# Shared down product of the routers: the last 64 rows as two whole passes, and another order of the first two tiles

## The edit

The last chunk's high and low parts lie on one tile of 128 partitions: high on 0 to 63, low on 64 to 127 of `hidden_hi[:, FULL]`. The last 64 rows of the down weights are loaded twice, once on each half. One pass with the high weights then gives high times high and low times high, a second one with the low weights high times low (and low times low, which was left out before). A tile has 17 passes of 128 rows instead of 15 of 128 and three of 64. In each block the first tile's last chunk is issued behind the first three chunks of the second tile. The down weights are split in one instruction on ScalarE and one on VectorE instead of two each.

```diff
-        hidden_lo = sb("hidden_lo", [P, NF, BW], F32R)
+        hidden_lo = sb("hidden_lo", [P, FULL, BW], F32R)
...
-                        sp.dma_start(wdown[0:TAIL, FULL, :], shared_down[FULL * P:SM, :]).then_inc(down_loaded, 16)
+                        for half in (slice(0, TAIL), slice(TAIL, P)):
+                            sp.dma_start(wdown[half, FULL, :], shared_down[FULL * P:SM, :]).then_inc(down_loaded, 16)
...
                         pool.wait_ge(hidden_hi_ready, m + 1)
-                        pool.tensor_tensor(hidden_lo[0:z, f, :], h[0:z, m % 2, :], hidden_hi[0:z, f, :].bitcast(F32), ALU.subtract).then_inc(hidden_lo_ready, 1)
+                        if f == FULL or m > 0 and f == 0:
+                            pool.wait_ge(hidden_lo_ready, m)
+                            pool.sem_inc(lo_order, 1)
+                        rest = hidden_lo[:, f, :] if f < FULL else hidden_hi[TAIL:P, FULL, :]
+                        pool.tensor_tensor(rest, h[0:z, m % 2, :], hidden_hi[0:z, f, :].bitcast(F32), ALU.subtract).then_inc(hidden_lo_ready, 1)
...
-                        act.wait_ge(down_loaded, 32)
-                        act.activation(wdown_hi[:, 0:FULL, :], wdown[:, 0:FULL, :], ACT.Copy).then_inc(down_hi_ready, 1)
-                        act.activation(wdown_hi[0:TAIL, FULL, :], wdown[0:TAIL, FULL, :], ACT.Copy).then_inc(down_hi_ready, 1)
+                        act.wait_ge(down_loaded, 48)
+                        act.activation(wdown_hi[:], wdown[:, 0:NF, :], ACT.Copy).then_inc(down_hi_ready, 1)
...
                 def down(i):
-                    for t in range(BT):
+                    def chunks(t, first, last):
                         n = i * BT + t
-                        if n == 0:
-                            pe.wait_ge(down_lo_ready, 2)
-                        if n >= 2:
+                        if first == 0 and n >= 2:
                             pe.wait_ge(acc_ready, n - 1)
-                        for f in range(NF):
+                        for f in range(first, last):
                             if t == 0:
                                 pe.wait_ge(hidden_lo_ready, i * NF + f + 1)
-                            z = P if f < FULL else TAIL
-                            for hs, ws in ((hidden_hi, wdown_hi), (hidden_lo, wdown_hi), (hidden_hi, wdown_lo)):
-                                m = pe.matmul(down_banks[n % 2], hs[0:z, f, t * P:(t + 1) * P], ws[0:z, f, :],
+                            whole = ((hidden_hi, wdown_hi), (hidden_lo, wdown_hi), (hidden_hi, wdown_lo))
+                            for hs, ws in whole if f < FULL else whole[::2]:
+                                m = pe.matmul(down_banks[n % 2], hs[:, f, t * P:(t + 1) * P], ws[:, f, :],
                                               start=(f == 0 and ws is wdown_hi and hs is hidden_hi), stop=(f == NF - 1 and ws is wdown_lo))
-                        m.then_inc(down_done, 1)
+                        if last == NF:
+                            m.then_inc(down_done, 1)
+
+                    if i == 0:
+                        pe.wait_ge(down_lo_ready, 1)
+                    chunks(0, 0, FULL)
+                    chunks(1, 0, 3)
+                    chunks(0, FULL, NF)
+                    chunks(1, 3, NF)
+                    chunks(2, 0, NF)
+                    chunks(3, 0, NF)
```

More of the change, by code:

```diff
@@ L1014, in stage_router @@
         gate_ready, h_ready, hidden_hi_ready, hidden_lo_ready = sem("gate_ready"), sem("h_ready"), sem("hidden_hi_ready"), sem("hidden_lo_ready")
-        down_done, acc_ready = sem("down_done"), sem("acc_ready")
+        down_done, acc_ready, lo_order = sem("down_done"), sem("acc_ready"), sem("lo_order")
         acc_stored = [sem(f"acc_stored{i}") for i in range(2)]
@@ L1133, in silu @@
                     if m == 0:
-                        act.wait_ge(down_lo_ready, 2)
+                        act.wait_ge(down_lo_ready, 1)
                     act.wait_ge(group_done, q + 1)
@@ L1255, in _ @@
                 low_rows(0)
-                v.wait_ge(down_hi_ready, 2)
-                v.tensor_tensor(wdown_lo[:, 0:FULL, :], wdown[:, 0:FULL, :], wdown_hi[:, 0:FULL, :].bitcast(F32), ALU.subtract).then_inc(down_lo_ready, 1)
-                v.tensor_tensor(wdown_lo[0:TAIL, FULL, :], wdown[0:TAIL, FULL, :], wdown_hi[0:TAIL, FULL, :].bitcast(F32), ALU.subtract).then_inc(down_lo_ready, 1)
+                v.wait_ge(down_hi_ready, 1)
+                v.tensor_tensor(wdown_lo[:], wdown[:, 0:NF, :], wdown_hi[:].bitcast(F32), ALU.subtract).then_inc(down_lo_ready, 1)
                 v.wait_ge(consts, N_CONST)
```

## The computation

```python
shared = jax.nn.silu(x @ sw_gate) * (x @ sw_up) @ sw_down      # x [2048, 512], sw_down [704, 512]
return (expert_out + shared).reshape(B, S, H)
```

## Where the time went without the edit

| what | value |
|---|---|
| median of 3 runs | 3333.53 us (3333.44 to 3342.7) |
| the profiled execution | 3328.34 us, span 3326.6 us |
| mean granted TensorE clock | 0.963 |
| PE busy over the span | 3112.0 us (94%) |
| first router stage, 853 to 1128 us | PE busy 251.38 of 275.00 us |
| second router stage, 2275 to 2525 us | PE busy 235.06 of 250.00 us |

### One profiled run, no edit

How to read it: one execution, slowest core, us unless ns; L and a number is a source line. 1 busy time by engine, 2 the same in 40 slices (tenths; PEclk the granted TensorE clock), 3 DMA queues, 4 the chain that set the end, 5 groups by cost and what they waited for, 6 DMA issues and landing times. The chain is left out here.

```text
span 3326.6 us, 62798 instructions
## 1 busy us (share of the span) xinstructions
PE 3112.0 (94%) x15708; PEld 2432.4 (73%) x15709; DVE 2078.8 (62%) x3844; ACT 1589.2 (48%) x2095; POOL 877.3 (26%) x767
## 2 busy tenths in 40 slices
PE   7979999999899899999999958969998999999996
PEld 6845555555577699999999923426777999999995
DVE  4256666663675366666666659988654666666664
ACT  2224444454311366666566656624124666656663
POOL 0011001100011243343444314430122443344332
PEclk9969999999899899999999979989999999999998
DMA  5331111220301377777776530124016777777754
GB/s 177 114 77 40 40 39 39 56 86 1 123 29 53 104 179 165 180 167 175 179 184 166 105 124 8 43 90 144 20 54 169 182 177 177 179 171 173 173 135 112
DMA packets 141322, 383.20 MB, mean 115 GB/s; under 512 B 22112, under 2 KB 22880, under 8 KB 137568
## 3 DMA queue, kind: packets, MB, share of 16 engines
q1 hardware_dynamic: 87456, 252.66, 24.1%
q0 software_dynamic: 52608, 127.69, 20.3%
q10 hardware_dynamic: 1152, 1.57, 0.2%
HBM read 281.42 MB, written 104.63 MB: 116 GB/s over the span
## 5 line engine op out<-in xcount | busy, mean ns | idle before, releaser
L1725 DVE TENSOR_TENSOR first_lo<-first_raw,first_hi x232 | 562.7, 2426 | 112.9 <-ACT first_hi L1668 112.9
L1622 POOL DMA_INDIRECT acc_rows<-g_y,first_ids_out x232 | 376.4, 1622 | 897.3 <-ACT g_y L1679 667.2
L1668 ACT ACTIVATE first_hi<-first_raw x232 | 469.5, 2024 | 40.7 <-DMA first_raw<-in_expert_weights_dram 24.0
L565 ACT ACTIVATE b_probs<-b_p_cols 128x1024 f32<-128x1024 f32 (+1 forms) x320 | 269.2, 893 | 299.0 <-PE b_p_cols L697 297.9
L1718 DVE TENSOR_TENSOR g_hidden<-g_gate,g_p_up 128x352 f32<-128x352 f32 x232 | 121.0, 521 | 450.0 <-PE g_p_up L1785 449.7
L1783 PE MATMUL g_p_gate<-first_hi,g_rows_hi 128*128 x928 | 321.6, 347 | 6.5 <-DVE first_lo L1725 6.5
L596 DVE TENSOR_REDUCE b_part_max<-b_p_ring 128x1 f32<-128x512 f32 x384 | 246.5, 686 | 117.7 <-PE b_p_ring L682 115.8
L1679 ACT ACTIVATE g_y<-g_p_y,first_rows_in 128x512 f32<-128x512 f32 x232 | 159.4, 687 | 332.2 <-PE g_p_y L1801 332.1
L1784 PE MATMUL g_p_gate<-first_lo,g_rows_hi 128*128 x928 | 303.0, 327 | 0.0
L1785 PE MATMUL g_p_gate<-first_hi,g_rows_lo 128*128 x928 | 302.0, 325 | 0.0
L1783 PE MATMUL g_p_up<-first_hi,g_rows_hi 128*128 x928 | 298.8, 322 | 0.0
(11 more groups left out here) (326 smaller groups left out, 6486.2 us busy)
## 6 DMA issues: line engine op xcount, KB each, us to landing
first_raw<-in_expert_weights_dram SPq DMA_DIRECT2D x248, 544.0 KB
acc_rows<-f_acc SPq DMA_DIRECT2D x34, 256.0 KB, 2.0
qk_hi<-a_hi SPq DMA_DIRECT2D x32, 256.0 KB, 2.5
qk_lo<-a_lo SPq DMA_DIRECT2D x32, 256.0 KB, 2.9
xn_rows<-f_xn SPq DMA_DIRECT2D x8, 1024.0 KB, 9.7
b_q_stack<-qk_hi SPq DMA_DIRECT2D x28, 256.0 KB
b_k_stack<-qk_hi SPq DMA_DIRECT2D x28, 256.0 KB
first_raw<-in_expert_weights_dram SPq DMA_DIRECT2D x2, 2176.0 KB, 9.0
```

What stands on the lines that cost most here:

```text
L565: act.activation(probs[:, q, :, 0:w], p_cols[:, m % NCOL, :, 0:w], ACT.Exp, scale=SCALE).then_inc(probs_ready, 1)
L1622: pool.indirect_dma_start(out=acc_rows, out_offset=bass.IndirectOffsetOnAxis(ap=ids_out[:, i:i + 1].bitcast(U32), axis=0), in_=y[:, n, :], ...
L1668: act.activation(hi[:, bass.ds(place, PIECE)], raw[:, bass.ds(source, PIECE)], ACT.Copy).then_inc(split_hi_ready, 1)
L1725: v.tensor_tensor(lo[:, bass.ds(place, PIECE)], raw[:, bass.ds(source, PIECE)], hi[:, bass.ds(place, PIECE)].bitcast(F32), ALU.subtract).t ...
```

## On the chip

Run time went down by 0.75%.

| what | before | after |
|---|---|---|
| median of 5 runs | 3333.53 us (3328.97 to 3342.7) | 3310.89 us (3305.05 to 3323.83) |
| the profiled execution | 3328.34 us, span 3326.6 us | 3323.83 us, span 3322.0 us |

The medians differ by 22.6 us. The ratio of after to before on record is 0.9925, with a 95% interval of 0.9906 to 0.9943; that is about 25 us less (19 to 31). The forecast was 3308 us, in a range of 3300 to 3320.

The account below looks back on a forecast made before the run. TensorE was taken to bound the router stages; 19.2 us from whole passes, 4.2 us from the covered wait and 1.4 us from slow passes sum to 25 us, giving about 3308 us, range 3300 to 3320.

Parts of the forecast that it names:

- TensorE sets the routers' time: Router stages: down-product passes follow each other on TensorE without a wait; VectorE's sums and the stores only follow the last.
- the last 64 rows as two whole passes: Down product: seventeen whole passes take 3.91 us a tile instead of 4.51, saving 0.60 us a tile, 19.2 us in all.
- The rival that the gaps belong to the change of bank: Down product: gaps around short passes come from changing bank; only one pass a tile, 7.4 us, and the wait saved: 3321 us.
- The order: Each layer's last block: three chunks of the second tile cover 2.1 us of the 2.44 us low-part wait, 4.2 us for two layers.
- slow passes behind it: After the last block's wait: 7 passes a layer at 0.43 us instead of 0.23, 2.8 us; at even odds 1.4 us gained.
- no wait in the first block: First block of a layer: no wait for the last chunk's low part, unlike the last block's 2.44 us.
- What was counted as free: Extra weight load, GpSimd's two waits and the wider weight split lie beside other work, costing TensorE nothing.
- The strongest way to no gain: Denser passes lower the clock: one tile in each of eight down products at 0.43 us loses 27 us, time stays 3335 us.

## Looking back

### Why the prediction was right

**TensorE sets the routers' time: right.** In the first three of a layer's four blocks (blocks 1 to 3) a down product is followed by the next product at once, so what it loses the stage loses. With a down product 2.51 us shorter in those blocks, from 18.06 to 15.55, and the wait in the last block covered, the two router stages together fell from 530.9 us to 506.3 us in the first trace and 504.3 us in a second one: 24.6 and 26.6 us, beside the 25 us that the measured ratio of 0.9925 stands for.

**Main cause: the last 64 rows as two whole passes.** One pass less and no long steps around the 64-row passes: the forecast was 0.60 us a tile, 19.2 us in all. In blocks 1 to 3 a down product lost 2.51 us, 0.63 us a tile. In the two last blocks the whole passes took it, under the new order, from 23.80 to 21.60 and from 23.95 to 21.67 us, measured to the experts' first pass. Six times 2.51 and these two make 19.5 us. With these passes alone, in the old order, the kernel took 3318.68 us against 3333.79 us (median of 17 runs of the kernel before), and its routers were 18.6 us shorter. The saving has two parts, as argued. A variant with three passes of 128 rows in place of three of 64, as many passes as before, took a down product of four tiles from 18.06 to 16.47 us, 0.10 us for each of the four long steps around a tile's short passes; leaving out the third pass took it to 15.55 us. Nearly two thirds of what these passes gain thus comes from not changing between 128 and 64 rows, and only one third from fewer passes. The Trainium skill, TensorEngine Tiling (Array Packing), section Tiling Modes, says that a change of tiling mode drains TensorE. Steps of 0.32 to 0.34 us instead of 0.23 into and out of the 64-row passes agree, though no trace here shows the mode itself.

**The rival that the gaps belong to the change of bank: wrong.** Had the long steps come from going to the other PSUM bank at each new tile, only the saved pass and the wait would have counted, 3321 us. The new order changes the bank twice more in each down product, and the steps there are 0.23 us. The gaps stayed with the 64-row passes where the order alone was changed, and were gone where those passes were.

**The order: right in kind, and 5.6 us in part by luck.** The last 64 rows' low part comes late in the last block of each layer, and the new order puts three chunks of the next tile into that wait. Forecast were 4.2 us for the wait and 1.4 us for slow passes behind it: 2.8 us for both layers, at even odds. In the last blocks' down products, taken to the experts' first pass, the new order with the 64-row passes kept gave 27.43 - 23.80 = 3.6 us and 25.96 - 23.95 = 2.0 us. It moves nine passes, 2.05 us, ahead of a wait of 2.44 us; 0.41 us of it are left. The slow passes were in one layer of the trace before:

```profile
1108.60:1112.00 3.40, 3.40 (x9) 2.60 (x8) 0.00 (x0) 0.00 (x0) 2.54 (x3) 0.51 0.84 251
```

The clock granted over these 3.4 us is 0.51, close to the lower level of 1.2 GHz. They cost about 1.5 us there. With the whole passes in the old order they were in both layers, and after a wait of 0.41 us they came in none of the traces. The 19.5 us of the passes and these 5.6 us make 25.1 us, beside the 24.6 and 26.6 us that the routers lost. Taken the other way round, with whole passes in both kernels, the order was worth more: 25.26 - 21.60 = 3.7 us and 25.22 - 21.67 = 3.6 us, 7.2 us together. That half of the slow passes was the right share is luck: one of two layers had them in that one trace. The forecast also read "no wait in the first block" from the block's second tile, where none can stand, as the first tile has already waited. It holds all the same: in the first tile the step into the 64-row passes is 934.36 - 934.04 = 0.32 us, with no wait.

**What was counted as free was free.** The second copy of 64 weight rows, the split of the weights in one instruction each and GpSimd's extra waits were put at no cost to TensorE. Its only wait in the down products is the 0.41 us for GpSimd in the last blocks, and that is as long with the new order alone, which has none of the three.

**The strongest way to no gain did not come.** It was that denser passes lower the clock, so that one tile in each down product steps at 0.43 us. In blocks 1 to 3 of every trace with whole passes the down product is 15.53 to 15.59 us (16.45 to 16.49 us with a third pass), so no slow pass is among them.

**What the total hides.** Outside the routers one and the same kernel varies more than half of the whole gain: the first layer's experts with the RWKV stage took 1131.3 us in one execution of the changed kernel and 1116.6 us in another, the second layer's experts 819.4 and 826.0 us. In the one with 1131.3 us ScalarE waited over 5 us for an expert's weights three times. The kernel before varies as much, 3328.08 to 3344.3 us in 17 runs, though no trace shows where. The range of the forecast, 12 us above and 8 us below, was about as wide as that.

### What to carry to other kernels

A remainder of 64 rows after chunks of 128 costs more than its passes: each change between 128 and 64 rows is paid again, in every tile. If a second operand part of the same shape multiplies the same weights, lay it on the other 64 partitions and load the weights on both halves; that saves a pass and both changes. Where one chunk is late, put it behind enough passes of the next output tile to cover the wait, and look for slow passes behind any wait that is left.

### What the runs showed of the hardware

Around the 64-row passes four steps are 0.32 to 0.34 us instead of 0.23 us: into the first, from the first to the second, and the same two again back at 128 rows. So the change costs 0.10 us twice in each direction, 0.40 us a tile; a step between two 64-row passes, the second to the third, is 0.23 to 0.24 us, so it is the change and not the short pass that costs. After a wait of 2.44 us TensorE stepped at 0.43 us in three of four last blocks, at granted clocks of 0.50 to 0.51, and not in the fourth; after 0.41 us in none of eight.

The late low part in the last block looks like a contention between GpSimd and VectorE. Timeline of POOL and of DVE in the changed kernel:

```profile
934.84 1.29 POOL L1105 TENSOR_TENSOR f_hidden_hi<-f_h,f_hidden_hi 64x512 fp32r<-64x512 f32 x1 [0.17 <-POOL f_hidden_lo L1105]
...
1097.06 1.29 POOL L1105 TENSOR_TENSOR f_hidden_lo<-f_h,f_hidden_hi 128x512 fp32r<-128x512 f32 x1 [4.41 <-ACT f_hidden_hi L1154]
1098.51 3.25 POOL L1105 TENSOR_TENSOR f_hidden_hi<-f_h,f_hidden_hi 64x512 fp32r<-64x512 f32 x1 [0.17 <-POOL f_hidden_lo L1105]
```

```profile
934.55 2.48 DVE L1198 TENSOR_TENSOR f_xT_lo<-f_p_mm,f_xT_hi 128x512 fp32r<-128x512 f32 x4 [0.45 <-ACT f_xT_hi L1134]
...
1093.64 2.42 DVE L1413 TENSOR_TENSOR first_lo<-first_raw,first_hi 128x2176 fp32r<-128x2176 f32 x1
...
1097.07 3.55 DVE L1413 TENSOR_TENSOR first_lo<-first_raw,first_hi 128x2176 fp32r<-128x2176 f32 x1
```

VectorE's subtraction takes 3.55 us instead of 2.42 when it starts together with one of GpSimd's (1.29 us), and GpSimd's next one, on 64 rows, 3.25 us: it ends 1.14 us after VectorE's. That is how two instructions look that run one after the other. In the first block the same GpSimd instruction took 1.29 us beside VectorE subtractions that read one of their inputs from PSUM (`f_p_mm`), where those of the last block read both from SBUF. By these rows 3.25 - 1.29 = 1.96 us of the wait of 2.44 us come from it, an estimate. The Trainium skill, SBUF — State Buffer, section SBUF: two separate sides, says that these engines share one pair of ports under an exclusive lock, and that a VectorE operation with two inputs in SBUF needs it too against a GpSimd operation that reads SBUF. The rows agree, and no run here moved one of the two away.
